# A graph-attention layer on eight cores: target scores of two heads spread by TensorE, the residual's bias behind the casts, masks packed two units at once

## The diff under test

- Target scores. Before, one matmul for each half made four rows, and both pairs of heads went out to DRAM and back, spread over the partitions. After, TensorE multiplies head 0's and head 1's weight column, broadcast to 128 columns, by x, so that the spread scores stand in PSUM; ScalarE copies one half and VectorE the other. The last two heads are turned out of `d_col` by a transpose and go over DRAM on SyncE's queue.
- Early signs and compares begin at chunk 4 of the prologue in place of 7, and cover four units in both.
- The residual's load waits for the last adjacency load in place of load 16, and its bias is added behind the cast for chunk 10 in place of ahead of all casts.
- Units 8 to 59 are packed two at once, after the second; the ring of masks has ten units in place of nine.

```diff
@@ -37,7 +37,8 @@
     HBANKS = 4
-    NMASK = 9
+    NMASK = 10
+    PAIRED = range(8, 60, 2)
     EDGE = [2, 5]
@@ -52,7 +53,8 @@
     SPREAD_AT = 12
-    RES_AT = 16
+    RES_CAST = CAST_FROM + 1
+    TURN_AT = 3
     XLOADS = [512, 512, 1024, 1024, 1024, 1024, 1024, 1024, 512, 512]
@@ -64,8 +66,8 @@
     NEGATED_EARLY = 2
-    EARLY_COMPARES = ((7, 0, 0), (8, 0, 1), (9, 1, 0), (10, 1, 1), (11, 2, 0), (12, 2, 1), (13, 3, 0), (14, 3, 1))
-    EARLY_SIGNS = ((7, 0), (8, 0), (10, 1), (11, 1), (13, 2), (14, 2))
+    EARLY_COMPARES = ((4, 0, 0), (5, 0, 1), (6, 1, 0), (7, 1, 1), (9, 2, 0), (10, 2, 1), (11, 3, 0), (13, 3, 1))
+    EARLY_SIGNS = ((4, 0), (5, 0), (7, 1), (8, 1), (10, 2), (11, 2), (13, 3), (14, 3))
     FIRST_PACK = 12
@@ -75,7 +77,7 @@
     HIGH_AT = 1
-    EARLY_SIGNED = 3
+    EARLY_SIGNED = 4
     FIRST_ENDS = 7
@@ -109,9 +111,16 @@
 
-        mask8 = sb("mask8", [P, NMASK, HP, UT, OWN], F8)
+        mask8 = sb("mask8", [P, NMASK // 2, HP, 2 * UT, OWN], F8)
         mask_words = (mask8[:, :, :, :, :].rearrange("p q h j m -> p (q h j m)").bitcast(I32)
-                      .rearrange("p (q h w) -> p q h w", q=NMASK, h=HP))
+                      .rearrange("p (q h w) -> p q h w", q=NMASK // 2, h=HP))
+        UNIT_WORDS = UT * OWN // 4
+
+        def mask_of(k, j, h):
+            return mask8[:, k % NMASK // 2, h, k % 2 * UT + j, :]
+
+        def masks_up_to(k):
+            return sum(1 for q in range(k + 1) if q // 2 * 2 not in PAIRED or q % 2) + (k // 2 * 2 in PAIRED and k % 2 == 0)
         d_bc = sb("d_bc", [P, HEADS, OWN], F32)
...
@@ -249,10 +261,13 @@
                 sp.dma_start(x_all[:, starts[i]:starts[i + 1]], xT[:, starts[i]:starts[i + 1]]).then_inc(x_loaded[i], 16)
+            sp.wait_ge(drows_copied, 1)
+            sp.dma_start(d_spread, d_rows[:, :]).then_inc(drows_stored, 16)
             sp.wait_ge(drows_stored, 16)
             sp.wait_ge(a_loaded[SPREAD_AT], 16)
-            sp.dma_start(d_bc[:, HP:HEADS, :], d_spread[HP:HEADS, :].partition_broadcast(P)).then_inc(dbc_loaded[1], 16)
-            sp.wait_ge(a_loaded[RES_AT], 16)
+            sp.dma_start(d_bc[:, HP:HEADS, :], d_spread.rearrange("(h b) p -> h (b p)", h=HEADS)[HP:HEADS, :]
+                         .partition_broadcast(P)).then_inc(dbc_loaded, 16)
+            sp.wait_ge(a_loaded[UNITS - 1], 16)
             sp.dma_start(x_res[:, :, :], x_own.rearrange("(b p) f -> p b f", p=P)).then_inc(res_loaded, 16)
@@ -278,14 +293,17 @@
 
+            def spread_target(h, half):
+                nc.tensor.matmul(ps[:, 2 + half, :], w_rhs[:, ROW + h:ROW + h + 1].to_broadcast([P, P]),
+                                 x_all[:, half * PIECE:(half + 1) * PIECE], start=True, stop=True).then_inc(dbc_ready, 1)
+
             loads = 0
...
                     loads += 1
-                if c < PASSES:
-                    nc.tensor.matmul(ps[0:HEADS, 2 + c, :], w_rhs[:, ROW:DCOLS], x_all[:, c * PIECE:(c + 1) * PIECE],
-                                     start=True, stop=True).then_inc(drows_ready, 1)
+                if c < OWN // PIECE:
+                    spread_target(0, c)
                 if c >= HBANKS // 2:
@@ -294,7 +312,18 @@
                 last.then_inc(h_ready, 1)
-
+                if c == OWN // PIECE - 1:
+                    pe.wait_ge(dbc_scalar, 1)
+                    spread_target(1, 0)
+                    pe.wait_ge(dbc_vector, 1)
+                    spread_target(1, 1)
+                if c == TURN_AT:
+                    pe.wait_ge(consts_ready, 1)
+                    pe.wait_ge(dcol_copied, BLKS // CH)
+                    nc.tensor.transpose(ps[0:HEADS * BLKS, 0, 0:P], d_col[:, :, :].rearrange("p h b -> p (h b)"),
+                                        ident[:, :]).then_inc(drows_ready, 1)
+
+            pe.wait_ge(drows_copied, 1)
             pe.wait_ge(mx_ready, 1)
@@ -305,7 +334,9 @@
                 elif b == 2:
-                    pe.wait_ge(drows_copied, PASSES)
+                    pe.wait_ge(dbc_scalar, HP)
+                elif b == 3:
+                    pe.wait_ge(dbc_vector, HP)
                 elif b == HBANK:
@@ -319,7 +350,7 @@
                     pe.wait_ge(lo_ready, k // VU + 1)
-                pe.wait_ge(masks_ready, k + 1)
+                pe.wait_ge(masks_ready, masks_up_to(k))
 
@@ -331,7 +362,7 @@
                         last = nc.tensor.matmul(ps[:, b, h * 2 * PW:(h + 1) * 2 * PW].rearrange("p (l w) -> p l w", l=2),
-                                                mask8[:, k % NMASK, h, j, m], v[:, :, h * PW:(h + 1) * PW],
+                                                mask_of(k, j, h)[:, m], v[:, :, h * PW:(h + 1) * PW],
                                                 start=False, stop=False, skip_group_check=True)
@@ -364,14 +395,17 @@
                 at = (i * TILES + u * UT + j) * HP + h
-                return nc.scalar.activation(mask8[:, k % NMASK, h, j, :], d_bc[:, i * HP + h, :],
+                return nc.scalar.activation(mask_of(k, j, h), d_bc[:, i * HP + h, :],
                                             ACT.Sign, bias=s_all[:, at:at + 1], saturate=False)
+
+            def copy_target(h):
+                act.wait_ge(dbc_ready, 2 * h + 1)
+                nc.scalar.copy(d_bc[:, h, 0:PIECE], ps[:, 2, :]).then_inc(dbc_scalar, 1)
 
...
             for c in range(CHUNKS):
-                if c < PASSES:
-                    act.wait_ge(drows_ready, c + 1)
-                    nc.scalar.copy(d_rows[:, c * PIECE:(c + 1) * PIECE], ps[0:HEADS, 2 + c, :]).then_inc(drows_copied, 1)
+                if c == 0:
+                    copy_target(0)
                 act.wait_ge(h_ready, c + 1)
@@ -380,11 +414,17 @@
                                tiles[:, :, :, 0:ROW].rearrange("p b t (s w) -> p b t s w", s=PASSES)).then_inc(h_copied, 1)
+                if c == OWN // PIECE - 1:
+                    copy_target(1)
+                if c == TURN_AT:
+                    act.wait_ge(drows_ready, 1)
+                    nc.scalar.copy(d_rows[:, :], ps[0:HEADS * BLKS, 0, 0:P]).then_inc(drows_copied, 1)
                 for at, k in EARLY_SIGNS:
...
                         j, h = scalar_pairs(k)[turn % 2]
-                        act.wait_ge(s_copied, 2)
-                        act.wait_ge(dbc_loaded[0], 16)
+                        act.wait_ge(s_copied, (k * UT + j) // CH + 1)
+                        act.wait_ge(dbc_scalar, h + 1)
+                        act.wait_ge(dbc_vector, h + 1)
                         last = sign(k, j, h)
...
@@ -496,24 +536,35 @@
                     at = (i * TILES + u * UT + j) * HP + h
-                    last = nc.vector.tensor_scalar(mask8[:, k % NMASK, h, j, :], d_bc[:, i * HP + h, :],
+                    last = nc.vector.tensor_scalar(mask_of(k, j, h), d_bc[:, i * HP + h, :],
                                                    neg_s[:, at:at + 1], 0.5, ALU.is_gt, ALU.subtract, saturate=False)
...
             def pack_unit(k):
+                paired = k // 2 * 2 in PAIRED
                 if k < UNITS:
                     dve.wait_ge(a_loaded[k], 16)
+                if paired and k % 2 == 0:
+                    return
                 dve.wait_ge(compared, k + 1)
                 dve.wait_ge(signs_ready, k + 1)
-                flags = mask_words[:, k % NMASK, :, :]
-                adj_words = adj_unit(k % UNITS).rearrange("p j m -> p (j m)").bitcast(I32)
+                units = 2 if paired else 1
+                u = (k + 1 - units) % UNITS
+                w0 = 0 if paired else k % 2 * UNIT_WORDS
+                flags = mask_words[:, k % NMASK // 2, :, w0:w0 + units * UNIT_WORDS]
+                halves, v = (adj_low, u) if u < ADJ_HALF else (adj_high, u - ADJ_HALF)
+                adj_words = halves[:, v:v + units, :, :].rearrange("p u j m -> p (u j m)").bitcast(I32)
                 nc.vector.scalar_tensor_tensor(flags, flags, SIGN_SHIFT,
-                                               adj_words.unsqueeze(1).to_broadcast([P, HP, UT * OWN // 4]),
+                                               adj_words.unsqueeze(1).to_broadcast([P, HP, units * UNIT_WORDS]),
                                                ALU.logical_shift_right, ALU.bitwise_and).then_inc(masks_ready, 1)
...
                 return nc.vector.tensor_scalar(neg_s[:, at], s_all[:, at], -1.0, None, ALU.mult)
+
+            def copy_target(h):
+                dve.wait_ge(dbc_ready, 2 * h + 2)
+                nc.vector.tensor_copy(d_bc[:, h, PIECE:OWN], ps[:, 3, :]).then_inc(dbc_vector, 1)
 
@@ -523,10 +574,14 @@
 
+                if c == 1:
+                    copy_target(0)
                 dve.wait_ge(h_copied, c + 1)
...
                 nc.vector.tensor_copy(s_tiles[:, :, c * CH:(c + 1) * CH, :], s_in_hp[:, :, c * CH:(c + 1) * CH, :]).then_inc(s_copied, 1)
+                if c == 1:
+                    copy_target(1)
                 if c == S_EARLY - 1:
@@ -536,7 +591,8 @@
                         j, h = vector_pairs(k)[pair]
```

(28 more changed lines are left out.)

## The program it belongs to

```python
h = (x @ weight.T).reshape(n, 4, 32)
alpha_src = sum(h * att_src, -1)                      # n x heads
alpha_dst = sum(h * att_dst, -1)
C = alpha_src[None, :, :] + alpha_dst[:, None, :]
tau = adj.T[..., None] * exp(maximum(0.2 * C, C))     # 8192 x 8192 x 4
att = tau / sum(tau, axis=1, keepdims=True)
z = einsum('mnh,nhf->mhf', adj.T[..., None] * att, h).reshape(n, 128) + bias
out = layernorm(x + z)
```

## Where the time went without the edit

| what | before |
|---|---|
| median of 3 runs | 260.96 us (260.62 to 274.34) |
| the profiled execution | 258.4 us, span of its slowest core 256.7 us |
| spans of the eight cores | 254.0 to 256.7 us |
| busy: PE, DVE, ACT, POOL | 212.6, 206.0, 204.1, 29.3 us |
| chain that ended last | PE 42%, ACT 23%, DVE 13%, issue 12%, DMA 6% |

### One profiled run, no edit

One profiled execution on the slowest core, in us unless ns is written; L12 is line 12 of the kernel. 1 busy time (PEld: TensorE's weight loads), 2 busy tenths in 40 slices (PEclk: granted clock), 3 DMA queues, 4 the chain that ended last, 5 costly groups with the idle time before them and its releaser, 6 DMA issues.

```text
span 256.7 us, 7352 instructions; the slowest of 8 cores (254.0 to 256.7 us)
## 1 busy us (share of the span) xinstructions
PE 212.6 (83%) x3289; PEld 208.5 (81%) x3289; DVE 206.0 (80%) x310; ACT 204.1 (80%) x227; POOL 29.3 (11%) x59
## 2 busy tenths in 40 slices
PE   8870858989999999997949006999999999999960
PEld 6670848979999999996949006999999999999960
DVE  2561798999999999979899005999999999990893
ACT  2531865999999999999999993799999999950231
POOL 2129119200000000010000000000100000000121
PEclk9997595999999999999997755899999999999995
DMA  6999999999999999999821231202022022000011
GB/s 122 291 342 135 84 85 87 90 85 89 112 180 84 89 102 98 103 85 89 76 22 20 19 46 21 45 4 42 4 45 45 3 45 43 3 3 3 3 43 41
DMA packets 10880, 18.77 MB, mean 73 GB/s; under 512 B 1116, under 2 KB 4316, under 8 KB 10592
## 3 DMA queue, kind: packets, MB, share of 16 engines
q0 software_dynamic: 6832, 11.87, 46.8%
q1 hardware_dynamic: 3728, 6.23, 9.3%
q10 hardware_dynamic: 288, 0.20, 0.2%
HBM read 41.03 MB, written 0.54 MB: 162 GB/s over the span
## 4 chain that ended last, share of the span: by engine, by line
PE 42%; ACT 23%; DVE 13%; issue 12%; DMA 6%; another core or an unknown queue 1%; POOLq 0%; POOL 0%; DVEq 0%; ACTq 0%
PE ps L333 24%; ACT mask L367 19%; PE ps L329 13%; DVE mask L499 4%; DMA d_bc<-d_spread 3%; DVE mask L510 3%; PE ps L294 3%; DMA d_spread<-d_rows 3%; ACT vals L402 2%; DVE fbuf L607 2%; PE ps L269 1%; DVE vals L599 1%; PE ps L287 1%; ACT hp L381 0%
## 5 line engine op out<-in xcount | busy, mean ns | idle before, releaser
L333 PE MATMUL ps<-vals,mask 128*128 128x132 f16 x2048 | 185.7, 223 | 14.7 <-issue 14.7
L367 ACT ACTIVATE mask<-d_bc,s_all 128x1024 fp8e4<-128x1024 f32 x166 | 174.6, 1136 | 14.1 <-DMA d_bc<-d_spread 8.3
L333 PEld LDWEIGHTS ps<-vals,mask 128*128 128x128 fp8e4 x2048 | 162.3, 98 | 14.9 <-issue 14.9
L329 PE MATMUL ps<-vals,x_all 128*128 128x132 f16 x512 | 91.0, 223 | 5.1 <-DVE mask L510 5.1
L329 PE MATMUL ps<-vals,adj_low 128*128 128x132 f16 x512 | 92.9, 225 | 1.1 <-DVE mask L510 1.1
L499 DVE TENSOR_SCALAR mask<-d_bc,neg_s 128x1024 fp8e4<-128x1024 f32 x90 | 65.3, 745 | 7.4 <-DMA d_bc<-d_spread 7.4
L329 PEld LDWEIGHTS ps<-vals,x_all 128*128 128x128 fp8e4 x512 | 49.8, 97 | 5.5 <-DVE mask L510 5.5
L329 PEld LDWEIGHTS ps<-vals,adj_low 128*128 128x128 fp8e4 x512 | 50.7, 99 | 1.3 <-DVE mask L510 1.3
L510 DVE SCALAR_TENSOR_TENSOR mask<-mask,x_all 128x1024 int32<-128x1024 int32 x32 | 38.8, 1216 | 4.3 <-DMA x_all<-in_adj 3.4
L510 DVE SCALAR_TENSOR_TENSOR mask<-mask,adj_low 128x1024 int32<-128x1024 int32 x32 | 38.9, 1216 | 0.1
L599 DVE TENSOR_TENSOR vals<-fbuf,vals 128x1056 f16<-128x1056 f32 (+1 forms) x16 | 19.4, 1215 | 16.0 <-DMA vals<-fbuf 16.0
(11 more groups left out here) (87 smaller groups left out, 72.3 us busy)
## 6 DMA issues: line engine op xcount, KB each, us to landing
adj_low<-in_adj POOLq DMA_DIRECT2D x16, 256.0 KB, 29.3
x_all<-in_adj POOLq DMA_DIRECT2D x16, 256.0 KB, 65.8
x_all<-in_xT SPq DMA_DIRECT2D x6, 512.0 KB, 10.1
vals<-fbuf POOLq DMA_DIRECT2D x7, 264.0 KB, 3.6
x_all<-in_xT SPq DMA_DIRECT2D x4, 256.0 KB, 8.6
d_bc<-d_spread POOLq DMA_DIRECT2D x1, 1024.0 KB, 8.9
d_bc<-d_spread SPq DMA_DIRECT2D x1, 1024.0 KB, 11.7
x_res<-in_x_own SPq DMA_DIRECT2D x1, 512.0 KB, 32.4
```

What stands on the lines that cost most here:

```text
L329: nc.tensor.matmul(ps[:, b, HP * 2 * PW:SETS * 2 * PW].rearrange("p (l h v) -> p l h v", l=2, h=HP), adj_unit(u)[:, j, m], v.rearrange("p ...
L333: last = nc.tensor.matmul(ps[:, b, h * 2 * PW:(h + 1) * 2 * PW].rearrange("p (l w) -> p l w", l=2), mask8[:, k % NMASK, h, j, m], v[:, :, ...
L367: return nc.scalar.activation(mask8[:, k % NMASK, h, j, :], d_bc[:, i * HP + h, :], ACT.Sign, bias=s_all[:, at:at + 1], saturate=False)
```

## Forecast, written ahead of the run

Two passes hold three engines at nearly the same pace, so only waiting, at the start and where the passes meet, could be won: 261 - 28 + 12 = 245, set at 244 us for other prologue waits, range 231 to 254.

## On the chip

New time over old: 1.0153, so slower.

The changed kernel is slower: 264.45 us median of 20 runs (261.92 to 265.94), against 260.55 us for 20 runs of the kernel before; the ratio is 1.0153, with a 95% interval of 1.0129 to 1.0177. The profiled execution took 261.92 us, the span of its slowest core is 260.2 us. Ratios leave out executions in which one die was over 1% longer than the other at a lower clock, or that took over 1.5% longer than the fastest of their kernel; both kernels can have them (one of the 20 of the kernel before took 274.34 us).

What follows compares the result with a forecast made beforehand.

Steps and rivals of the forecast that it cites:

- the second pass should start near 128 rather than 156.6: 28 us: Where the passes meet: with the add two casts later and packs 30 and 31 ending earlier, 28 us gained.
- 7 us off the start: Prologue: TensorE spreading the target scores, in place of the trip through DRAM, was to take 7 us off.
- Adjacency in 8 us earlier: First pass: 1 MB and the residual's load leave the full DMA stretch, so loads end some 8 us earlier.
- 11 us back and 1 for the clock: Second pass: pack of 42 and 43, behind a cast queued behind the add, costs 11 us; half clock about 1.
- The strongest way to no gain: Second pass: add stalls casts and TensorE for 24 us, plus 4 at half clock; 261 us; no separate chance given.

## Review

### Why the prediction was wrong

It said 244 us, faster with a chance of 0.91; measured were 264.45 us, slower by 1.53%.

**The main cause.** The bias add reads one row of 512 bytes in DRAM 1024 times. That lasts 16 to 29 us on a core, and while it runs TensorE gets no instruction packets and stands for up to 16.3 us in the kernel after. The change moved this add from the place where the passes meet into the second pass and did not shorten it. As ratios to the kernel before:

| | without the add | add at the old place | add at the new place |
|---|---|---|---|
| rest as before | 0.9711 | 1 | 1.0105 |
| rest as after | 0.9608 | 1.0052 | 1.0153 |

The move costs 1.0% in both rows, about 2.7 us. The 1.0052 is the weakest of these numbers: six of the twelve executions with the add put back took 268 to 274 us and are not in it. The rest of the change (target scores by TensorE, early signs, packs of two, the ring) is worth 1.0% without the add (0.9608 against 0.9711, whose intervals just touch), and costs 0.5% with the add at its old place. The add costs 7.5 us in the kernel before (2.9%) and 14.2 us in the kernel after (5.4%). With the same add reading 1024 different rows the kernel after took 250.15 us, ratio 0.9596; with the one row written and not added it still took 263.92 us, ratio 1.02. Why the instruction packets stay away while the add is slow, no run shows.

**The step that failed: "the second pass should start near 128 rather than 156.6: 28 us".** It took the stretch from 130 to 154 us as one in which TensorE did nothing. TensorE worked from 134.2 to 141.8 us there (3.83 and 3.82 us of each 4 from 134 to 142), finished the first pass and opened the second at 141.2 us. The stall of 14.7 us came at 141.8 us, inside the first unit of the second pass; it belonged to the add, not to the place. So the 28 us were this stall and some 13 us for a first pass that would end earlier. Of the 13, the full clock showed 2.3 us as a mean of cores (the second pass opened at 142.1 us before and at 139.8 after), and the slowest core none: it opened at 145.6 us, 4.4 us later than before. Of the stall, which was taken off in full at the old place and put back at 12 us, the slowest core had 12.6 us again. From its opening to TensorE's last product the second pass took 107.0 us before and 106.3 after.

**7 us off the start.** TensorE's 8.78 us and ScalarE's 8.28 us of waiting did go, yet the first weighted values came at 37.58 us instead of 39.55: 2 us (2.8 us as a mean of the eight cores). Other waits came in their place: from 5 to 40 us ScalarE now stood 13.0 us for TensorE's products, where it had stood 8.9, and TensorE 2.9 us for VectorE's copy of the spread scores. The last load of x was in at 27.5 us and not at 19.1, with two adjacency loads now issued at 12 us beside it; with these two held back x was in by 19.6 us, and that changed the time by nothing that can be told (ratio 1.0127).

**Adjacency in 8 us earlier.** On the slowest core the DMA engines were still full until 128 us (share 1.01 from 124 to 128 us, 0.29 from 128 to 132), where on the slowest core before they fell to 0.75 from 126 and to 0.40 from 128. The last adjacency packet came at 129.5 us as a mean of the eight cores, against 130.7. So 1.5 MB taken out of that stretch brought 1 us. Letting the other thirty adjacency loads go 8 us earlier, in the run with the first two held back, left it at 129.1 us. And what the start gives is in part waited for again: TensorE's waits for masks up to 120 us were 1.1 to 3.2 us before and 3.1 to 6.8 us after, on cores at the full clock.

**11 us back and 1 for the clock.** Right in size: TensorE stood 12.6 us on the slowest core, from 162.8 to 175.5 us, at half of the clock (1.2 GHz) when it went on, and the add landed 27.0 us after its issue where 24 us of running were forecast. That the size agrees is luck, since the mechanism was another one. The forecast had the pack wait behind a cast that queued behind the add; the profile gives "issue", and the instruction queue is empty for 27 us (145.5 to 172.9). VectorE's waits for the residual (6.3 us) and the casts (6.1 us over the whole run) lay beside it, and TensorE waited for no mask after 120 us on that core.

The Trainium skill, "Runtime: NRT & Kernel Launch", section "Instruction fetch mechanics", says that an engine's instructions are refilled in blocks of 16 KiB over a DMA queue of its own, and that crossing a block is mostly hidden. The trace agrees on the blocks (26 packets, 0.43 MB, most of them 7 to 10 us apart); the hiding did not hold beside the add, where the missing block cost 12.6 us. The Trainium skill, "DMA: Bandwidth & Descriptors", section "Queues, rings and completion order", says that a DMA engine takes the queues with work in turn, and drains a whole packet, typically about 9 to 17 descriptors and at most 64, before it changes over. If the trace's 1024 small transfers are such descriptors, 64 of them fall to each of the 16 engines (an estimate): at the typical size an instruction block would get its turn within the add, and at the limit it would wait for all of it. No run here shows how they were grouped. Measured was no instruction block for 27 us.

**Why the same add costs more after.** This is argued from the traces and was not isolated. On the kernel before, part of the stall was free: without the add TensorE waits 5.0 to 6.6 us for masks past 180 us, and with it not at all. The kernel after has less to hide a stall in: without the add it waits 3.7 to 3.8 us there on cores at the full clock and 1.7 us on cores at 0.81.

**The lower clock.** In the kernel after many cores get only 0.81 of TensorE's clock through the first pass: 74 of 160 cores in 20 runs show a mean under 0.9, and the slowest core is one of them in 17 of 20. In the 33 runs of the kernel before that were taken beside the experiments it was 6 of 264. It comes with the rest of the change and not with the move: 4 of 88 where the move was made alone, 42 of 96 where it was undone. But it is not why the add costs more, for it goes with about 3 us whether the add is there or not: in the kernel after the cores under 0.9 took 258.4 us as a mean and the others 255.1, and with the add left out 248.0 and 244.9. That it also holds the gain of the rest of the change down to 1.0% is argued from these numbers. Why this kernel gets the lower clock more often is open.

The strongest way to no gain that was named, the add stalling TensorE's stream for its full length in the second pass, with 261 us, named the right event, but with 28 us for the stall and its after-effects, where the stall was 12.6 us. That it came within 4 us of 264.45 is luck: it put 28 us back against the same 28 us taken off, and neither came in full.

### What to carry to other kernels

Before a wait is counted as a gain, look at what ends it, and at every row between the two that seem to bound it. The add took its 16 to 29 us at the new place too, and moving it from a stretch with other waits into the second pass made it dearer by 1.0%. Read "issue" on TensorE together with the instruction queue's packets; if none come, look for a slow transfer beside it, and shorten that one. Be wary of one DMA that reads the same row of DRAM a thousand times to fill all partitions. A kernel that keeps the bias and reads it less often was not run.

### What the runs showed of the hardware

- Read from one DRAM row, on eight cores at once, 1024 packets of 512 bytes with accumulation landed 16 to 29 us after their issue behind a cast, and 128 packets of 4096 bytes without accumulation in 15.6 to 27.7 us. From 1024 rows, 1024 packets of 512 bytes landed in 6.7 to 9.8 us accumulating on GpSimd's queue behind a cast, and in 4.0 to 5.4 us as a plain load on SyncE's.
- In three of the four profiles that read the one row at the new place, the add or write took 15.6 to 20.1 us on four cores and 24.7 to 28.9 us on the other four; in the fourth it took 26.3 to 29.4 us on all eight. No run shows what decides it.
- While TensorE's instructions were held back in the kernel before, the DMA engines moved 20 GB/s. Their busy share from 134 to 150 us was 0.16 to 0.21 on cores 6 and 7 and 0.66 to 1.03 on cores 2 to 5, and the stalls were alike (13.5 and 14.7 us, 10.9 to 15.0 us): a low busy share does not mean that instructions get through.
- The granted clock stood at 0.81 on pairs of neighbouring cores (4 to 7 in the profile after, 0 and 1 before), through the first pass and into the second. In the kernel after it lasted to 162 to 169 us; after a long stall the clock was 0.50 (1.2 GHz) for some microseconds, and then 1.00 (2.4 GHz) to the end of the pass. With the add left out it went from 0.81 to 1.00 at 169 us with no stall before.
- On a core at 0.81, 151 products were recorded in 10 us where a core at 1.00 that never waits has 176, yet on cores at the full clock TensorE waited 3.1 to 6.8 us for masks before 120 us and on those at 0.81 at most 0.8 us: waits in the first pass hide part of a lower clock.
